# Transposed maxima and transposed outputs move from a PSUM bank of their own into the two bank rings

**Profiler page.** The page is one execution under the profiler, slowest core; times in us unless marked ns, Lnnn a source line. Parts: engine busy times, 40 slices in busy tenths (PEclk is TensorE's granted clock), DMA queues, the critical chain, the costliest instruction groups (busy, mean ns, idle before and its releaser), DMA issues. The chain is left out here.

```text
span 882.4 us, 24386 instructions
## 1 busy us (share of the span) xinstructions
PE 702.9 (80%) x7456; PEld 415.7 (47%) x7456; DVE 692.6 (78%) x1787; ACT 543.7 (62%) x1009; POOL 399.4 (45%) x975
## 2 busy tenths in 40 slices
PE   1867399999989989998998998999987756498910
PEld 1434265555545544554554554555542752366700
DVE  6674587889878877886986896889861589688997
ACT  1654126777757776775775775777776455477514
POOL 4464224556545554553653554555546322001143
PEclk9998658999989998997997997999989788699955
DMA  4799941221221221221221222122000000000003
GB/s 125 272 405 408 377 99 42 67 62 51 68 69 45 60 54 45 66 67 34 58 66 46 58 58 64 45 67 53 21 2 2 1 1 0 1 1 0 2 0 95
DMA packets 67658, 67.38 MB, mean 76 GB/s; under 512 B 10017, under 2 KB 58210, under 8 KB 67554
## 3 DMA queue, kind: packets, MB, share of 16 engines
q1 hardware_dynamic: 67554, 65.90, 23.8%
HBM read 33.23 MB, written 31.72 MB: 74 GB/s over the span
## 5 line engine op out<-in xcount | busy, mean ns | idle before, releaser
L906 DVE TENSOR_REDUCE nmax<-psum 128x1 f32<-128x512 f32 (+3 forms) x768 | 408.9, 593 | 79.8 <-PE psum L750 78.8
L877 ACT ACTIVATE probs<-psum 128x512 f32<-128x512 f32 x640 | 347.9, 597 | 156.7 <-PE psum L778 155.0
L683 POOL TENSOR_SCALAR_AFFINE_SELECT probs<-probs 128x256 f32<-128x256 f32 (+1 forms) x448 | 188.1, 440 | 220.3 <-ACT probs L877 220.1
L746 PE MATMUL psum<-k_st,q_st 48*128 48x512 bf16 (+3 forms) x1024 | 267.3, 319 | 15.4 <-DVE psum L956 13.8
L778 PE MATMUL psum<-q_st,k_st 51*128 51x512 bf16 (+3 forms) x1024 | 220.0, 311 | 22.4 <-issue 16.6
L748 PE MATMUL psum<-diag_r,diag_l 64*128 64x128 bf16 x1024 | 209.8, 227 | 0.0
L750 PE MATMUL psum<-diag_r,diag_l 64*128 64x64 bf16 x1024 | 187.2, 195 | 0.0
L795 PE MATMUL psum<-probs,v_aug 128*17 128x512 f32 (+3 forms) x2048 | 171.8, 456 | 1.2 <-POOL probs L683 1.2
L750 PEld LDWEIGHTS psum<-diag_r,diag_l 64*128 64x128 bf16 x1024 | 102.8, 101 | 42.8 <-issue 7.6
L778 PEld LDWEIGHTS psum<-q_st,k_st 51*128 51x128 bf16 x1024 | 70.0, 96 | 91.2 <-ACT probs L877 41.8
L748 PEld LDWEIGHTS psum<-diag_r,diag_l 64*128 64x128 bf16 x1024 | 100.4, 98 | 7.7 <-issue 1.1
(11 more groups left out here) (159 smaller groups left out, 875.0 us busy)
## 6 DMA issues: line engine op xcount, KB each, us to landing
q_st<-q_scratch SPq DMA_DIRECT2D x128, 96.0 KB, 2.3
k_st<-k_scratch SPq DMA_DIRECT2D x128, 96.0 KB, 2.4
q_scratch<-probs SPq DMA_DIRECT2D x16, 384.0 KB, 4.3
k_scratch<-probs SPq DMA_DIRECT2D x16, 384.0 KB, 4.1
v_scratch<-v_out SPq DMA_DIRECT2D x8, 544.0 KB, 5.5
v_aug<-v_scratch SPq DMA_DIRECT2D x64, 68.0 KB, 1.9
q_scratch<-probs SPq DMA_DIRECT2D x16, 256.0 KB, 4.3
k_scratch<-probs SPq DMA_DIRECT2D x16, 256.0 KB, 4.1
```

Source lines behind the costliest of these rows:

```text
L683: ins = nc.gpsimd.affine_select(out=v, in_=v, compare_op=ALU.is_ge, fill=0.0, base=0, pattern=[[0, v.shape[1]], [1, P]], channel_multiplie ...
L746: nc.tensor.matmul(bank[:, a * w:(a + 1) * w], q_st[r0:r0 + KR, s, qb * P:w], k_st[r0:r0 + KR, s, 0:w], start=True, stop=False)
L877: nc.scalar.activation(probs[:, p % 2, g, j % 2], psum[:, exp_bank(p, j), :], ACT.Exp, scale=SCALE).then_inc(s_prob, 1)
L906: nc.vector.tensor_reduce(nmax[:, p % 2, qb, combos[0]:combos[-1] + 1:2], bank[:, 0:len(combos) * w].rearrange("p (a n) -> p a n", n=w), A ...
```

**Starting point.**

| What | Value |
|---|---|
| median of 3 runs | 886.59 us |
| profiled execution: time, span | 884.21 us, 882.4 us |
| PE busy | 702.9 us (80%) |
| DVE busy | 692.6 us (78%) |
| ACT busy | 543.7 us (62%) |
| POOL busy | 399.4 us (45%) |
| mean granted TensorE clock | 0.89 |

**Reference program.**

```python
A1 = jnp.einsum('bhqd,bhkd->bhqk', Q1, K1) * scaling
A2 = jnp.einsum('bhqd,bhkd->bhqk', Q2, K2) * scaling
A1 = jnp.where(causal, A1, neg_inf)
A2 = jnp.where(causal, A2, neg_inf)
attn = jax.nn.softmax(A1, -1) - lam * jax.nn.softmax(A2, -1)
O = jnp.einsum('bhqk,bhkd->bhqd', attn, V)
rms = jnp.sqrt(jnp.mean(O * O, -1, keepdims=True) + EPS)
O = O / rms * rms_scale * (1.0 - LAMBDA_INIT)
```

**Change tried.** Bank 7 joins the max-tile ring, which now has four banks and 13 entries per pair: 12 tiles, and the transposed outputs between tiles 1 and 2. The three score banks now have 11 entries per pair: 10 pieces, and the transposed maxima between pieces 8 and 9. Banks go round by place; where the entries of a row are no multiple of the banks, the last ones alternate between two. Every user waits for the last user of its bank. The other edits hand the bank's number to the functions that read it.

```diff
-        EXP_BANK, RING, PV_BANK, OT_BANK = (0, 1, 2), (3, 4, 5), 6, 7
+        EXP_BANK, RING, PV_BANK = (0, 1, 2), (3, 4, 5, 7), 6
...
-        def exp_bank(p, j):
-            return EXP_BANK[(PIECES * p + j) % 3]
-        def exp_distance(p, j):
-            return {0: 2, 1: 2, 2: 5}.get(PIECES * p + j, 3)
+        EXP_ORDER = (0, 1, 2, 3, 4, 5, 6, 7, 8, "maxima", 9)
+        RING_ORDER = (0, 1, "outputs") + tuple(range(2, MT))
+        def ring_banks(count, banks):
+            if count % banks == 0:
+                return [i % banks for i in range(count)]
+            pairs_left = -count % banks
+            return [i % banks if i < count - 2 * pairs_left else (i - count) % 2 for i in range(count)]
+        def last_user(order, ring, present, b, p, entry):
+            banks = ring_banks(len(order) * PAIRS, len(ring))
+            place = len(order) * p + order.index(entry)
+            row, at = (1 if not isinstance(b, int) else b), place
+            bank, first = banks[place], row
+            while True:
+                at -= 1
+                if at < 0:
+                    row, at = row - 1, at + len(banks)
+                if row < 0:
+                    return None
+                if banks[at] == bank and present(row, at // len(order), order[at % len(order)]):
+                    return b + (row - first), at // len(order), order[at % len(order)]
+        def exp_bank(p, entry):
+            return EXP_BANK[ring_banks(len(EXP_ORDER) * PAIRS, len(EXP_BANK))[len(EXP_ORDER) * p + EXP_ORDER.index(entry)]]
+        def exp_present(row, p, entry):
+            return entry != "maxima" or PAIRS * row + p + ROWS_AHEAD < PAIRS * B
+        def exp_free(pe, b, p, entry):
+            last = last_user(EXP_ORDER, EXP_BANK, exp_present, b, p, entry)
+            if last:
+                row, pair, user = last
+                n = PAIRS * row + pair
+                if user == "maxima":
+                    pe.wait_ge(s_mtc, n + ROWS_AHEAD + 1)
+                else:
+                    pe.wait_ge(s_prob, PIECES * n + user + 1)
+        def ring_bank(p, entry):
+            return RING[ring_banks(len(RING_ORDER) * PAIRS, len(RING))[len(RING_ORDER) * p + RING_ORDER.index(entry)]]
+        def ring_present(row, p, entry):
+            n = PAIRS * row + p
+            return n >= 2 if entry == "outputs" else n + MAX_AHEAD < PAIRS * B
+        def ring_free(pe, b, p, entry):
+            last = last_user(RING_ORDER, RING, ring_present, b, p, entry)
+            if last:
+                row, pair, user = last
+                n = PAIRS * row + pair
+                if user == "outputs":
+                    pe.wait_ge(s_oh, n - 1)
+                else:
+                    pe.wait_ge(s_maxr, MT * (n + MAX_AHEAD) + user + 1)
+            else:
+                pe.wait_ge(s_maxr, MT * MAX_AHEAD)
...
-                def max_tile(at, k):
+                def max_tile(at, k, bank):
                     _, p, n = at
-                    i = MT * n + k
-                    bank = psum[:, RING[k % 3], :]
                     if k == 0:
                         b = at[0]
                         pe.wait_ge(s_load[p], 64 * (b + 1))
-                    if positive(i - 2):
-                        pe.wait_ge(s_maxr, i - 2)
...
-                def max_transpose(at):
+                def max_transpose(at, bank):
                     _, p, n = at
                     pe.wait_ge(s_msplit, n + 1)
-                    if positive(n - ROWS_AHEAD - 1):
-                        pe.wait_ge(s_oh, n - ROWS_AHEAD - 1)
-                    if positive(n):
-                        pe.wait_ge(s_mtc, n)
-                    dst = psum[:, OT_BANK, :].bitcast(BF16)
+                    dst = psum[:, bank, :].bitcast(BF16)
...
                 def scores(b, p, j):
-                    i = PIECES * (PAIRS * b + p) + j
                     if j == 0:
                         pe.wait_ge(s_mrow[p], 64 * (b + 1))
-                    if positive(i - exp_distance(p, j) + 1):
-                        pe.wait_ge(s_prob, i - exp_distance(p, j) + 1)
+                    exp_free(pe, b, p, j)
...
-                def out_transpose(at):
+                def out_transpose(at, bank):
                     _, p, n = at
                     pe.wait_ge(s_pvc, n + 1)
-                    if positive(n):
-                        pe.wait_ge(s_oh, n)
-                    m = n + 1 + ROWS_AHEAD
-                    pe.wait_ge(s_mtc, min(m + 1, PAIRS * B) if isinstance(m, int) else m + 1)
                     for t in range(QB):
-                        ins = nc.tensor.transpose(psum[:, OT_BANK, t * P:(t + 1) * P], o_t[:, t * P:(t + 1) * P],
+                        ins = nc.tensor.transpose(psum[:, bank, t * P:(t + 1) * P], o_t[:, t * P:(t + 1) * P],
                                                   ident[:, :])
...
                                 if ahead:
-                                    max_tile(ahead, k)
+                                    ring_free(pe, b, p, k)
+                                    max_tile(ahead, k, psum[:, ring_bank(p, k), :])
                                     k += 1
                             if j == 1 and pair_at(b, p, -2):
-                                out_transpose(pair_at(b, p, -2))
+                                ring_free(pe, b, p, "outputs")
+                                out_transpose(pair_at(b, p, -2), ring_bank(p, "outputs"))
                             if j in (3, 6) and prev:
                                 values(prev, j // 3 - 1)
                             if j == 8 and rows_ahead:
-                                max_transpose(rows_ahead)
+                                exp_free(pe, b, p, "maxima")
+                                max_transpose(rows_ahead, exp_bank(p, "maxima"))
...
-                def rows_copy(at):
+                def rows_copy(at, bank):
...
-                    nc.scalar.copy(nrow[:, p % 2, :], psum[:, OT_BANK, :].bitcast(BF16)[0:12, 0:N]).then_inc(s_mtc, 1)
+                    nc.scalar.copy(nrow[:, p % 2, :], psum[:, bank, :].bitcast(BF16)[0:12, 0:N]).then_inc(s_mtc, 1)
...
-                def normalise(at):
+                def normalise(at, bank):
                     _, p, n = at
                     dve.wait_ge(s_ot, n + 1)
-                    ot = psum[:, OT_BANK, :].rearrange("p (t c v) -> p t c v", t=QB, c=4)
+                    if positive(n):
+                        dve.wait_ge(s_oh, n)
+                    ot = psum[:, bank, :].rearrange("p (t c v) -> p t c v", t=QB, c=4)
```

More of the change, by code:

```diff
@@ L837, in _ @@
                     for k in range(MT):
-                        max_tile((0, n, n), k)
+                        i = MT * n + k
+                        if i >= len(RING):
+                            pe.wait_ge(s_maxr, i + 1 - len(RING))
+                        max_tile((0, n, n), k, psum[:, RING[i % len(RING)], :])
                     if n >= 1:
-                        max_transpose((0, n - 1, n - 1))
+                        max_transpose((0, n - 1, n - 1), EXP_BANK[n - 1])
+                pe.wait_ge(s_mtc, ROWS_AHEAD)
                 over_rows(pe, body)
                 last = (B - 1, PAIRS - 1, PAIRS * B - 1)
-                out_transpose((B - 1, PAIRS - 2, PAIRS * B - 2))
+                pe.wait_ge(s_oh, PAIRS * B - 2)
+                out_transpose((B - 1, PAIRS - 2, PAIRS * B - 2), RING[0])
                 for part in range(2):
                     values(last, part)
-                out_transpose(last)
+                out_transpose(last, RING[1])
             @block.scalar
             def _(act):
-                def rows_copy(at):
+                def rows_copy(at, bank):
                     _, p, n = at
@@ L881, in body @@
                             if g == 4 and pair_at(b, p, ROWS_AHEAD):
-                                rows_copy(pair_at(b, p, ROWS_AHEAD))
+                                rows_copy(pair_at(b, p, ROWS_AHEAD), exp_bank(p, "maxima"))
                             if g == 3 and pair_at(b, p, -1):
@@ L888, in _ @@
                 for n in range(ROWS_AHEAD):
-                    rows_copy((0, n, n))
+                    rows_copy((0, n, n), EXP_BANK[n])
                 for s in range(2):
@@ L945, in body @@
                             if g == 0 and pair_at(b, p, -2):
-                                normalise(pair_at(b, p, -2))
+                                normalise(pair_at(b, p, -2), ring_bank(p, "outputs"))
                             if g == 4 and is_last(b) and p == HEADS_AT:
@@ L958, in _ @@
                     for k in range(MT):
-                        max_tile((0, n, n), k)
+                        max_tile((0, n, n), k, psum[:, RING[(MT * n + k) % len(RING)], :])
                 over_rows(dve, body)
-                for p in range(PAIRS - 2, PAIRS):
-                    normalise((B - 1, p, PAIRS * (B - 1) + p))
+                for i in range(2):
+                    p = PAIRS - 2 + i
```

(1 more changed line is left out.)

**Estimate beforehand.** The prediction took a loop through TensorE and ScalarE as the bound: 0.45 us later less 0.1 us for the fourth max-tile bank, net 0.35 us times 62 pairs, 22 us, lowered to 20: 906 us, range 884 to 923.

**After the run.** Run time went up by 2.2%.

The changed kernel takes 906.74 us (median of 4 runs, 904.81 to 908.0) against 886.48 us before: ratio 1.0224, 95% interval 1.0199 to 1.0249. It is 20 us slower. The mean granted TensorE clock is 0.888 in the profiled execution after and 0.89 before, so the clock is not the difference.

A forecast was written before the change was run, and what follows sets the result against it.

The forecast's parts named there:

- that wait: Attention pair: waiting for ScalarE's copy of the maxima moves from the output transposes to piece 1, delaying it to 311.23.
- The other ending: Copy done before TensorE reaches piece 1: old wait gone, 0.31 us per pair, 19 us, about 867 us; faster, chance 0.13.
- The strongest rival: From the follow-ups, no chance given: piece 0 waiting for piece 8's exponential costs the time; 904 to 908 or 897 to 903 us.
- The overlap: Output transposes behind piece 1 and its max tile: up to 0.63 us later, about 0.45 us where the two overlap fully.
- the fourth bank: Max-tile ring: tiles 6 to 11 may run one tile further ahead of VectorE, giving back 0.1 us a pair.
- The row's end: Last score pieces of a row: two banks alternate and piece 0 waits too; no size given.
- the forecast sum of 20: All 62 pairs: net 0.35 us each, 22 us, taken as 20 us for stretches of lower clock.
- the loop before: Attention pair in the old kernel: period is a loop through TensorE and ScalarE, closing over the maxima copy every 8.06 us.

**Why the prediction was right.**

**What it said.** An ordinary pair is a loop through TensorE and ScalarE that closes over ScalarE's copy of the transposed maxima; the change takes the wait for that copy off the output transposes but puts it before piece 1 of the next pair, one score piece and one max tile earlier in TensorE's program; the fourth max-tile bank gives a little back. Forecast 906 us; measured 906.74 us, against 886.48 before (ratio 1.0224, interval 1.0199 to 1.0249).

**The main cause is that wait.** With three score banks and 11 entries a pair, the bank of piece 1 is the one that the copy reads, and so the wait cost more where it went than it had cost before. In the changed kernel piece 1 starts 0.06 us after the copy's end, and the output transposes 0.54 us after it instead of 0.14 us. The other ending that the prediction named, the copy done before TensorE comes to piece 1, did not come: pieces wait for the copy 57 times, 16.0 us in all. Two runs take the wait away in different manners. With ScalarE's copy moved ahead of the exponential of piece 9, and nothing else touched, the changed kernel took 876.92 us, 29.8 us less. With ScalarE as it was and one unused entry in the round of the score banks, so that piece 1 gets a bank that is free earlier, it took 874.64 us. The work on the data is the same in all three. With the maxima alone moved and the outputs left in a bank of their own the kernel took 921.71 us, 35 us more than before, so the outputs' move is not what costs.

**The strongest rival was that piece 0 waits longer**, now for the exponential of piece 8 instead of 7. That wait is there in the changed kernel, 0.29 us a pair, but it is there at 0.29 us in both of these faster variants too. It is not the cause.

**The overlap was sized well, the fourth bank too small.** The prediction took about 0.45 us for the wait's new place, a value between nothing and 0.63 us that it does not work out, and measured are 0.54 - 0.14 = 0.40 us; with the maxima alone moved a pair took 8.50 us instead of 8.06, 0.44 us more. It took 0.1 us for the fourth bank; from piece 4 to the second half of the values TensorE takes 0.97 instead of 1.16 us, 0.19 us, and with the outputs put back and only three banks for the max tiles a pair took 0.21 us more (8.50 us). So an ordinary pair lost 0.23 us (8.06 to 8.29) and not the 0.35 us of the forecast.

**The row's end was named but not priced, and made up for it.** The prediction said that two score banks alternate there and that piece 0 waits too, and put no figure on it. In the trace piece 9 of a row's last pair waits 0.52 us for the exponential of piece 8, and these pairs take 8.92 us instead of 8.02, 6.2 us over seven rows. Piece 0 does wait for the copy: at the start of row 1 it stands 1.07 us, and that pair takes 9.07 us instead of 8.29. Together the first pairs of rows take 6.0 us more, though five of the seven scatter by more than 1 us. So the ordinary pairs lost 9.5 us in all, far short of the forecast sum of 20, and the ends and starts of rows filled it up. The mechanism was right; that the forecast came within 1 us is luck, since two terms were off in opposite directions.

**What was too simple was the loop before.** The prediction took the copy to be what sets the pair, and the kernel without that wait to take 867 us, 0.31 us a pair less. With the copy moved ahead of the last exponential in the kernel before, the output transposes stopped waiting, but the kernel took 883.94 us (ratio 0.9976, interval 0.9953 to 0.9999) and the pair 8.00 us instead of 8.06: TensorE took 0.34 us longer between piece 4 and the second half of the values (1.50 instead of 1.16 us). With four max-tile banks the same move takes the pair from 8.29 to 7.83 us. Nor did the changed kernel come down to 867 us once piece 1 no longer waited: it took 876.92 and 874.64 us. So the kernel before stood at two limits 0.06 us a pair apart, the copy and its three max-tile banks. The change lifted the second and tightened the first, and the first set the time. That the second limit runs through VectorE's reductions is read from the trace (VectorE works without a gap except for 0.71 us a pair, and that place shrinks to 0.25 us with four banks) and from the difference between three banks and four; no run changed the length of a reduction.

**What stays open:** how much of the 6.0 us in the first pairs of rows is the change's. Five of these pairs stand behind a jump back of the loop and scatter; they hold 3.4 us. Of the two others row 1 loses 0.8 us to piece 0's wait for the copy. Row 7 loses 1.9 us: the same wait, 1.08 us, and behind it the granted clock fell to 0.53 and the first half of the values took 2.34 instead of 1.27 us; no run tells whether the wait brought that about. No run put the outputs alone into the max-tile ring with the maxima left in a bank of their own.

**What to carry to other kernels.**

When a buffer joins a ring, write down for every entry which instruction frees its bank and where in the program of the waiting engine the wait for it stands. A wait that moves ahead of work which used to run before it can cost more than it cost where it was: here it went ahead of one piece and one max tile and cost 0.40 us more a pair. Count the entries against the banks: one unused entry (11 to 12 on three banks) moved the wait to where the copy was long done, and did away with the special case at the row's end, for 32 us. A wait of 0.36 us in the profile is worth 0.36 us only if no other limit lies closer: here one change that lost 20 us and another that gained under 3 us alone gained 10 us together.

**What the hardware showed that was not expected.**

The pairs behind a jump back to the loop's start are dear. Rows 1 to 6 are one loop, so there are five jumps back; the pair behind each takes 13.7 to 15.2 us in the kernel before, 14.7 in the mean, against 8.06 for an ordinary one, while the first pairs of rows 1 and 7, reached without a jump back, take 8.29 and 8.38. That is some 33 us in five pairs. TensorE's timeline in the kernel before shows the gap, and then slow values:

```profile
329.34 0.38 PE L778 MATMUL psum<-q_st,k_st 51*128 51x512 bf16 x1 [3.33 <-issue]
...
333.60 2.33 PE L795 MATMUL psum<-probs,v_aug 128*17 128x512 f32 x16
```

The engine stands for 3.33 us with nothing that the profile could name as the releaser. In the whole trace a piece waits in this way five times, 16.6 us together, as often as there are jumps back. Then the clock falls, as the busy time by stretches shows for the kernel before (stretch, length, busy us of each engine, granted clock, share of DMA, GB/s):

```profile
318.00:326.00 8.00, 7.72 (x105) 4.32 (x101) 7.22 (x17) 6.09 (x13) 4.71 (x15) 1.00 0.30 83
326.00:329.20 3.20, 0.01 (x1) 0.00 (x0) 0.74 (x2) 1.16 (x3) 2.44 (x8) 1.00 0.05 10
329.20:333.50 4.30, 3.59 (x23) 1.96 (x23) 2.75 (x7) 1.96 (x4) 0.61 (x2) 0.65 0.37 98
333.50:337.40 3.90, 3.90 (x37) 1.63 (x34) 1.89 (x4) 1.22 (x3) 0.41 (x1) 0.51 0.07 22
```

After the gap the granted clock is 0.65 and then 0.51, which is the lower level of 1.2 GHz, and the first half of the values takes 2.33 instead of 1.27 us. The Trainium skill, "Runtime: NRT & Kernel Launch", section "Instruction fetch mechanics", says that a taken branch whose target lies outside the two pages at hand makes the engine wait until the target's page is fetched. The trace agrees in that of the first pairs of rows 1 to 7 only those behind a jump back are long, 14.7 against 8.3 us in the mean; no run here took the loop apart to test it.
